# A transformer layer on eight cores: a fourth raw weight place, keys after the second block of four, mirrored blocks copied first, own rows loaded one by one, squares first in the last tile

## The chip, the cores and the metric

One Trainium2 chip; the same program runs on its eight cores, each on its own rows, with no exchange between them. Each core has TensorE (PE: matmuls; PEld: its weight loads), VectorE (DVE), ScalarE (ACT), GpSimd (POOL) and SyncE (SP, which here issues every DMA). The time is device microseconds of the slowest core. The kernel before takes 2823.44 us, the median of 3 runs (2820.42 to 2824.25).

## What is computed

Input x is 2 sequences of 8192 rows of 1024, in float32. With `rms` and `ln` over the last axis:

```
h = rms(x)*g1;  q,k,v = h@Wq, h@Wk, h@Wv          # 8 heads of 128
o = causal linear attention in chunks of 128       # o_i = sum_{j<=i} (q_i.k_j) v_j
a = x + (rms(o)*go) @ Wo
a = a + (silu(rms(a)*g2 @ Wgate) * (rms(a)*g2 @ Wup)) @ Wdown     # 4096 wide
y = ln(x + a)
z = ln(y + gelu((y@U1)@V1 + b1) @ U2 @ V2 + b2)    # rank 256, 4096 wide
```

## The kernel before

Every matmul is split for precision: an operand is kept as a first part and the rest in the narrower format that TensorE reads, and a product is two matmuls (`product`, lines 374 and 375). So each operand that comes out of PSUM costs one ScalarE copy (first part) and one VectorE operation (`second`, L1117, or `rest`, L1121: the rest), and each weight chunk costs one ScalarE copy (`split_hi`, L797, 1024 columns) and one GpSimd subtraction (`split_lo`, L328).

Each core owns 2048 rows. **The prefix.** The attention state that the earlier rows leave is wanted first. The kernel reads the 6144 rows before its own (zeros where there are none) in 12 groups `g` of 512, each as 4 blocks `c` of 128 plus a fifth load of one of the own blocks of the later tiles, which is only squared. A block is squared and scaled, split into a pair (`y1` on ScalarE L838, `y2` on VectorE L1155), and multiplied with itself into the Gram matrix, 12 pieces a group, only the upper triangle (`PIECES`). VectorE adds the pieces up in `vt` (L1147). In the last group the pieces are followed by transposes that give the lower triangle (`CLOSE`, `SYM`); ScalarE copies these blocks to their mirrored place (`mirror(m)`, L882, ten of them) and makes the first part of each row of blocks (`row_pair(kc)`, L877) once VectorE has scaled it (`row_scaled`, L1189). Then the state is Wk^T G Wv: a first product with Wv (lines 489 and 491, "wv","s"), whose first chunk waits for the evacuation of each PSUM bank that `CLOSE` used, and for VectorE's rows 0 and 1 (`gp2`); then one with Wk, into `ssb`. Between these the own rows of tile 0 are scaled (`turn_in`, L1175) and transposed (`turn_h0`).

**The tiles.** The own rows go through as 4 tiles `t` of 512 rows, all stages in one fixed order on PE: 8 attention heads; Wo; gate and up, 32 columns of blocks `oc`, with the down product of each group of four behind the next group; U1; then V1 and U2 together, 32 blocks `oc`; V2. The V, K and Q products of tile t+1 are put into tile t: V around U1, K into V1/U2 (one `k_unit` of 16 matmuls after each fourth block), Q after V2. In V1/U2 a block is 4 matmuls of V1, GELU on ScalarE (L1086), two VectorE operations (L1418, L1117), and 4 matmuls of U2 two blocks later.

**Weights.** 608 chunks of 512 KB are streamed in the order of `weight_chunks`. A chunk j is loaded by SP into raw place j mod NR (NR = 3) when GpSimd has finished chunk j-NR (`w2`); ScalarE copies it into weight place j mod NS (NS = 6) when PE has finished chunk j-6 (the call `freed(key)` at a fixed point of ScalarE's order lets it go as far as chunk `AT[key]+6`, and waits there for that chunk's event and for the DMA); GpSimd follows. All queues are in order: while ScalarE waits in `freed` for a DMA, the PSUM copies behind it wait too. SP's order is written by hand: `loads(n)` issues all chunks below n, n being a named chunk plus `lead` = NS+NR+1, and between such calls stand the other transfers: b2 and g1 (512 KB each, one row read 128 times) and the own rows of the next tile.

In the heads, ScalarE's order for a head h is: three copies of the scores (L970), for h = 0 the pair of the state (`sp1` L975; VectorE's `sp2`), the root of head h-2, the keys' transposed pair (`kt1` L982; VectorE's `kt2` L1296), `first_o(h-2)` (L959) and `square_o(h-1)` (L963). `mean_square` (L531) on PE waits for the square.

## Time and profile before

| what | value |
|---|---|
| time, median of 3 runs | 2823.44 us |
| the profiled execution, its time | 2823.69 us |
| its span (slowest core, 7) | 2822.2 us |
| spans of the eight cores | 2801.7 to 2822.2 us |
| PE busy, core 7 | 2699.5 us (96%) |
| ACT, DVE, POOL busy | 1299.6, 1167.8, 1627.9 us |
| HBM read by a core | 371.22 MB |

PE is the busiest engine in all 40 slices but the first. In a row of the timeline the numbers are start and duration in us, and in brackets the engine's idle time before it and what ended it. PEclk is the share of full clock granted to TensorE: 1.00 is 2.4 GHz, 0.50 is 1.2 GHz.

### The profile page before, as it was taken

The page shows a single profiled execution, that of the slowest core. Times are in us where ns is not written, and L with a number is a line of the kernel's source. Part 1 is how long each engine was busy: PE and PEld are TensorE (multiplying, and loading weights), DVE is VectorE, ACT ScalarE, POOL GpSimd, SP SyncE. Part 2 cuts the span into 40 slices and gives each one's busy share as a digit, 9 for nine tenths or more (in the row PEclk, how much of TensorE's full clock was granted, in tenths as well). Part 3 has the DMA queues.
Part 4 walks back from the last instruction along what each step waited for, and adds up shares of the span by engine and source line. Part 5 has one row for each costly group of instructions (what it writes and reads, how often), then busy time and mean ns, then how long its engine had stood idle before and what let it go on. Part 6 is the DMA issues. An engine that isn't in the chain of part 4 may idle for free.

```text
span 2822.2 us, 39717 instructions; the slowest of 8 cores (2801.7 to 2822.2 us)
## 1 busy us (share of the span) xinstructions
PE 2699.5 (96%) x12734; PEld 2260.4 (80%) x12734; DVE 1167.8 (41%) x1741; ACT 1299.6 (46%) x1856; POOL 1627.9 (58%) x700
## 2 busy tenths in 40 slices
PE   6998999999999999999999999999999989999987
PEld 5987887888888777788887878788887868888876
DVE  3656215323324565233334564233244653222256
ACT  5663346434334555433434555343335554433344
POOL 2431561676666651776666643766658626766655
PEclk9999999999999999999999999999999999999998
DMA  6551341555454461655544552555445434555532
GB/s 189 187 165 35 112 139 47 137 152 163 139 151 125 143 187 41 158 157 148 146 140 126 145 161 71 164 161 147 138 124 151 141 123 120 158 149 141 150 100 88
DMA packets 448727, 382.18 MB, mean 135 GB/s; under 512 B 11752, under 2 KB 372240, under 8 KB 448528
## 3 DMA queue, kind: packets, MB, share of 16 engines
q1 hardware_dynamic: 448528, 379.65, 46.5%
q8 instruction: 110, 1.80, 0.3%
q14 instruction: 89, 0.73, 0.1%
HBM read 371.22 MB, written 8.39 MB: 135 GB/s over the span
## 4 chain that ended last, share of the span: by engine, by line
PE 79%; issue 5%; ACT 4%; DVE 4%; DMA 4%; POOL 3%; SPq 1%; POOLq 0%; DVEq 0%; ACTq 0%
PE ps L374 38%; PE ps L375 38%; POOL wr L328 2%; DMA raw<-wg 2%; PE ps L379 1%; DMA ht<-xin 1%; PE ps L489 1%; PE ps L491 1%; ACT rh L970 1%; SPq L262 1%; ACT wr L797 1%; POOL ht L344 1%; ACT tmp L953 1%; DVE ps L1262 1%; DVE rq L1117 1%
## 5 line engine op out<-in xcount | busy, mean ns | idle before, releaser
L328 POOL TENSOR_TENSOR wr<-raw,wr 128x1024 fp32r<-128x1024 f32 x608 | 1470.6, 2428 | 1102.4 <-ACT wr L797 1101.8
L797 ACT ACTIVATE wr<-raw 128x1024 fp32r<-128x1024 f32 x608 | 636.3, 1055 | 556.2 <-PE ps L375 369.7
L374 PE MATMUL ps<-rk,wr 128*128 128x512 f32 (+1 forms) x2256 | 845.0, 379 | 31.6 <-DVE rk L1117 19.7
L375 PE MATMUL ps<-rk,wr 128*128 128x512 f32 (+1 forms) x2256 | 841.4, 378 | 0.0
L374 PE MATMUL ps<-wr,rq 128*128 128x512 f32 x1344 | 530.1, 394 | 4.2 <-DVE rq L1117 2.4
L375 PE MATMUL ps<-wr,rq 128*128 128x512 f32 x1344 | 525.1, 391 | 0.0
L374 PEld LDWEIGHTS ps<-rk,wr 128*128 128x128 f32 x2256 | 429.0, 190 | 113.6 <-issue 36.7
L375 PEld LDWEIGHTS ps<-rk,wr 128*128 128x128 f32 x2256 | 429.0, 190 | 76.9
L1361 DVE TENSOR_TENSOR ps<-vt,ps 128x512 f32<-128x512 f32 x128 | 89.1, 696 | 582.7 <-PE ps L375 535.0
L374 PEld LDWEIGHTS ps<-wr,rq 128*128 128x128 f32 x1344 | 253.7, 189 | 60.1 <-issue 7.9
L375 PEld LDWEIGHTS ps<-wr,rq 128*128 128x128 f32 x1344 | 253.6, 189 | 54.4 <-issue 2.2
L1117 DVE SCALAR_TENSOR_TENSOR rq<-rq,ps 128x512 fp32r<-128x512 f32 x304 | 208.9, 688 | 203.2 <-ACT rq L1032 147.7
L1351 DVE SCALAR_TENSOR_TENSOR xt<-ps,xt 128x512 f32<-128x512 f32 x256 | 176.7, 691 | 221.7 <-PE ps L375 221.2
L374 PE MATMUL ps<-rq,wr 128*128 128x512 f32 x512 | 201.7, 394 | 13.1 <-DVE rq L1117 11.4
L1032 ACT ACTIVATE rq<-ps 128x512 fp32r<-128x512 f32 x128 | 76.3, 596 | 278.6 <-DVE ps L1361 278.6
L374 PE MATMUL ps<-rh,wr 128*128 128x512 f32 x512 | 200.5, 392 | 1.7 <-DVE rv L1121 1.7
L375 PE MATMUL ps<-rq,wr 128*128 128x512 f32 x512 | 200.9, 392 | 0.0
L375 PE MATMUL ps<-rh,wr 128*128 128x512 f32 x512 | 200.2, 391 | 0.0
L1029 ACT ACTIVATE vt<-ps 128x512 f32<-128x512 f32 x128 | 76.2, 596 | 140.2 <-PE ps L375 140.0
L374 PEld LDWEIGHTS ps<-rq,wr 128*128 128x128 f32 x512 | 96.9, 189 | 37.1 <-issue 17.3
L1086 ACT ACTIVATE ps<-ps,b1c 128x512 f32<-128x512 f32 x128 | 83.7, 657 | 86.0 <-PE ps L375 86.0
L1418 DVE TENSOR_SCALAR rq<-ps 128x512 fp32r<-128x512 f32 x128 | 88.5, 691 | 68.3 <-ACT ps L1086 68.2
(128 smaller groups left out, 3286.4 us busy)
## 6 DMA issues: line engine op xcount, KB each, us to landing
raw<-wg SPq DMA_DIRECT2D x128, 512.0 KB, 4.5
raw<-wu SPq DMA_DIRECT2D x128, 512.0 KB, 4.5
raw<-wd SPq DMA_DIRECT2D x128, 512.0 KB, 4.1
ht<-xin SPq DMA_DIRECT2D x60, 512.0 KB, 4.8
raw<-wv SPq DMA_DIRECT2D x40, 512.0 KB, 4.1
raw<-wk SPq DMA_DIRECT2D x40, 512.0 KB, 4.2
raw<-u SPq DMA_DIRECT2D x40, 512.0 KB, 4.0
raw<-v SPq DMA_DIRECT2D x40, 512.0 KB, 4.2
```

The source lines that it names most:

```text
L262: sp.dma_start(tile[:, a:a + 1024], bass.AP(xin, row * D, [[D, 128], [1, D]])).then_inc(*up(name, *event))
L328: gp.tensor_sub(cols(wr, s + 1024, 1024), cols(raw, r, 1024), f32(wr, s, 1024)).then_inc(*up("w2", j))
L374: pe.matmul(out, cols(left, lo[0], 128), cols(right, ro[0], n), start=first, stop=False)
L375: return pe.matmul(out, cols(left, lo[0] + lo[1], 128), cols(right, ro[0] + ro[1], n), start=False, stop=last)
L797: s.activation(cols(wr, (j % NS) * 2048, 1024), cols(raw, (j % NR) * 1024, 1024), AF.Copy, scale=CW).then_inc(*up("w1", j))
L1029: s.activation(cols(vt, sg_at[oc % 2], 512), ps[oc % 2][:, :], AF.Silu, scale=64.0).then_inc(*up("silu", t, oc))
L1032: s.activation(cols(rq, (oc % 8) * 1024, 512), ps[2 + oc % 2][:, :], AF.Copy, scale=SIXTY4).then_inc(*up("m1", t, oc))
L1086: s.activation(bank, bank, AF.Gelu_apprx_tanh, bias=b1c[:, oc:oc + 1], scale=4096.0).then_inc(*up("gelu", t, oc))
L1117: v.scalar_tensor_tensor(dst, first, -63.0, src, ALU.mult, ALU.add).then_inc(*up(name, *event))
L1351: v.scalar_tensor_tensor(a, ps[4 + (c % 2 if g < NG - 1 else half)][:, :], 4096.0, a, ALU.mult, ALU.add).then_inc(*up("down", t, g, half, c))
L1361: v.tensor_tensor(bank, cols(vt, sg_at[oc % 2], 512), bank, ALU.mult).then_inc(*up("m", t, oc))
L1418: v.tensor_scalar(cols(rq, a, 512), bank, SIXTY4, None, ALU.mult).then_inc(*up("hid1", t, oc))
```

## The change

The diff has six edits. (1) NR is 4: a fourth raw place; the tile `spare` goes, and the two-sided temporary `h0_tmp` uses `ssb` for block 0 and `tmp` for blocks 1 to 3, so that `turn_in(0, c)` waits for the transposes of block c-1, and `turn_in(0, 3)` moves behind the state of head 1. (2) In tiles 0 to 2, in V1/U2, the unit of keys stands after blocks 1, 5, ..., 25 instead of 3, 7, ..., 27 (the last one stays at the end); the chunk of Wk is loaded ahead of that of V1, and on ScalarE `freed("u2")` stands before `key`. (3) ScalarE copies mirrored blocks 6 to 9 in a row, and only then makes rows 3 to 7. (4) The four own blocks of tile 0 are loaded one in each of the groups 2 to 5 instead of four in group 2, and the small transposes of b1 and g1, with VectorE's copies of them, move behind the first piece and the first four `y2`. (5) For head 0 the state pair (`sp1`, `sp2`) stands behind `kt1`, `kt2`. (6) In the last tile `square_o(h-1)` stands before `first_o(h-2)`.

```diff
-NR = 3
+NR = 4
...
         for i in range(8):
+            if t + 1 < NT and i < 7:
+                columns("wk", (t + 1,), i, D, ("pe_k", t + 1, i))
             out.append((("v1", t, i), "v1", i * 512, [[INTER, 128], [128 * INTER, 2], [1, 512]], ("pe_v1", t, i * 4 + 3)))
-            if t + 1 < NT:
-                columns("wk", (t + 1,), i, D, ("pe_k", t + 1, i))
             out.append((("u2", t, i), "u2", i * 512 * RANK, [[RANK, 128], [128 * RANK, 4], [1, RANK]], ("pe_u2", t, i * 4 + 3)))
+        if t + 1 < NT:
+            columns("wk", (t + 1,), 7, D, ("pe_k", t + 1, 7))
...
-        spare = sbuf("spare", 1024)
...
-            return spare[:, 0:1024] if c % 2 == 0 else tmp[:, 1024:2048]
+            return ssb[:, 0:1024] if c == 0 else tmp[:, 1024:2048]
...
+                if 2 <= g < 2 + CPT:
+                    rows(xt, (g - 2) * 1024, PRE + (g - 2) * 128, "dma_x%d" % (g - 2), 0)
                 if g == 2:
-                    for c in range(CPT):
-                        rows(xt, c * 1024, PRE + c * 128, "dma_x%d" % c, 0)
                     sp.wait_ge(*on("small", 1))
...
             for g in range(NPG - 1):
                 for p in range(NP):
+                    if g == 0 and p == 1:
+                        small()
...
-                    if t + 1 < NT and oc % 4 == 3 and oc < IC - 1:
+                    if t + 1 < NT and oc % 4 == 1 and oc < IC - 4:
                         k_unit(t + 1, oc // 4)
...
-            for kc in range(3, KC - 1):
-                mirror(kc + 3)
+            for m in range(6, len(SYM)):
+                mirror(m)
+            for kc in range(3, KC):
                 row_pair(kc)
-            row_pair(KC - 1)
...
-                    if h == 0:
-                        s.wait_ge(*on("pe_q", t, H - 1))
-                        s.wait_ge(*on("state", t - 1 if t else "s", H - 1))
-                        s.activation(cols(rh, sp_at, 1024), ssb[:, :], AF.Copy, scale=SIXTY4).then_inc(*up("sp1", t))
                     if h >= 2:
                         root(h - 2)
...
                         s.activation(cols(rh, kt_at, 512), ps[6][:, :], AF.Copy).then_inc(*up("kt1", t, h))
+                    if h == 0:
+                        s.wait_ge(*on("pe_q", t, H - 1))
+                        s.wait_ge(*on("state", t - 1 if t else "s", H - 1))
+                        s.activation(cols(rh, sp_at, 1024), ssb[:, :], AF.Copy, scale=SIXTY4).then_inc(*up("sp1", t))
+                    if t + 1 == NT and h >= 1:
+                        square_o(h - 1)
                     if h >= 2:
                         first_o(h - 2)
-                    if h >= 1:
+                    if t + 1 < NT and h >= 1:
                         square_o(h - 1)
...
+                    if oc % 4 == 1:
+                        if oc > 4:
+                            freed("u2", t, oc // 4 - 1)
+                        if t + 1 < NT and oc < IC - 4:
+                            key(t + 1, oc // 4)
                     if oc % 4 == 3:
                         freed("v1", t, oc // 4)
-                        if t + 1 < NT and oc < IC - 1:
-                            key(t + 1, oc // 4)
-                    if oc % 4 == 1 and oc > 4:
-                        freed("u2", t, oc // 4 - 1)
...
+                freed("u2", t, 7)
                 if t + 1 < NT:
                     key(t + 1, H - 1)
-                freed("u2", t, 7)
...
                         v.tensor_copy(cols(rh, kt_at + 512, 512), ps[7][:, :]).then_inc(*up("kt2", t, h))
+                    if h == 0:
+                        v.wait_ge(*on("sp1", t))
+                        second(cols(rh, sp_at + 1024, 1024), f32(rh, sp_at, 1024), ssb[:, :], "sp2", t)
```

## Rows read from the trace of the kernel before

**Rows 1.** The page, busy time of each engine, share of span, instructions.
```profile
PE 2699.5 (96%) x12734; PEld 2260.4 (80%) x12734; DVE 1167.8 (41%) x1741; ACT 1299.6 (46%) x1856; POOL 1627.9 (58%) x700
```

**Rows 2.** The cores: span, mean granted clock.
```profile
core 3: 2801.7 us, clock 0.987
...
core 7: 2822.2 us, clock 0.983
```

**Rows 3.** Who PE waited for: us in total, times, longest.
```profile
PE ps L374 <- DVE rq L1117: 27.9, 13, 4.5
PE ps L374 <- DVE rk L1117: 19.7, 9, 7.3
```

**Rows 4.** Stretches: length, busy (x) of PE, PEld, DVE, ACT, POOL, clock, DMA.
```profile
937.48:944.74 7.26, 7.26 (x34) 6.01 (x32) 4.14 (x6) 4.49 (x6) 4.48 (x3) 1.00 0.55 170
...
247.00:253.80 6.80, 3.22 (x7) 2.17 (x8) 6.80 (x7) 3.80 (x7) 0.00 (x0) 0.50 0.00 1
...
892.10:895.50 3.40, 3.40 (x9) 2.66 (x10) 1.88 (x4) 3.40 (x6) 2.57 (x2) 0.50 0.75 229
```

**Rows 5.** Timeline of the first group: start, duration, instruction, idle before it.
```profile
17.11 3.01 POOL L344 TENSOR_SCALAR ht<-ht,sm 128x1024 f32<-128x1024 f32 x1 [2.52 <-DVE rq L1155]
...
22.75 0.77 PE L374 MATMUL ps<-rq 128*128 128x512 f32 x1 [2.19 <-DVE rq L1155]
```

**Rows 6.** Timeline of the second and third group.
```profile
41.75 3.45 SPq L262 DMA_DIRECT2D xt<-xin  x4
...
58.88 1.06 ACT L824 ACTIVATE tmp<-ht 128x1024 f32<-128x1024 f32 x1 [11.87 <-DMA ht<-xin]
...
64.98 0.77 PE L374 MATMUL ps<-rq 128*128 128x512 f32 x1 [1.53 <-DVE rq L1155]
```

**Rows 7.** Timeline of the end of the prefix.
```profile
242.96 2.35 DVE L1117 SCALAR_TENSOR_TENSOR rk<-rq,vt 128x1024 fp32r<-128x1024 f32 x2
...
249.89 0.37 ACT L882 ACTIVATE vt<-ps 128x256 f32<-128x256 f32 x1
...
250.40 0.77 PE L489 MATMUL ps<-wr,rq 128*128 128x512 f32 x1 [7.48 <-ACT vt L882]
```

**Rows 8.** Timeline of head 0 of tile 1.
```profile
1047.06 1.23 DVE L1117 SCALAR_TENSOR_TENSOR rh<-rh,ssb 128x1024 fp32r<-128x1024 f32 x1
...
1047.59 0.63 PE L379 MATMUL ps<-ident,rk 128*128 128x128 f32 x4 [0.74 <-ACT rh L982]
```

**Rows 9.** Timeline of gate and up in tile 1, where b2, g1 and rows load.
```profile
1162.32 6.56 SPq L262 DMA_DIRECT2D vt<-xin  x2
1168.99 1.64 SPq L257 DMA_DIRECT2D raw<-wg  x1
...
1180.15 1.06 ACT L797 ACTIVATE wr<-raw 128x1024 fp32r<-128x1024 f32 x1 [6.07 <-DMA raw<-wg]
...
1182.74 0.76 PE L374 MATMUL ps<-rk,wr 128*128 128x512 f32 x1 [4.36 <-DVE rq L1117]
```

**Rows 10.** Timeline of tile 0 between the last down product and U1.
```profile
886.19 1.06 ACT L797 ACTIVATE wr<-raw 128x1024 fp32r<-128x1024 f32 x1 [2.05 <-DMA raw<-wv]
...
891.98 0.64 PE L374 MATMUL ps<-rk,wr 128*128 128x512 f32 x1 [1.88 <-DVE rk L1117]
```

**Rows 11.** Timeline of V1/U2 in tile 0.
```profile
921.04 0.47 PE L374 MATMUL ps<-rq,wr 128*128 128x512 f32 x1 [2.73 <-DVE rq L1117]
...
926.86 0.60 ACT L928 ACTIVATE rk<-ps 128x512 fp32r<-128x512 f32 x1 [2.00 <-PE ps L375]
...
931.40 1.06 ACT L797 ACTIVATE wr<-raw 128x1024 fp32r<-128x1024 f32 x1 [0.24 <-PE ps L375]
932.36 0.64 ACT L1086 ACTIVATE ps<-ps,b1c 128x512 f32<-128x512 f32 x1
...
933.11 0.69 DVE L1418 TENSOR_SCALAR rq<-ps 128x512 fp32r<-128x512 f32 x1 [0.37 <-ACT ps L1086]
```

**Rows 12.** Timeline of the heads in the last tile.
```profile
2296.87 0.60 ACT L959 ACTIVATE rq<-ps 128x512 fp32r<-128x512 f32 x1 [0.96 <-DVE ps L1262]
```

More of the change, by code:

```diff
@@ L1159, in dve_program @@
                             add_piece(g - 1, p)
+                if g == 0:
+                    small()
             def turn_in(t, c):
@@ L1164, in turn_in @@
                     if c >= 2:
-                        v.wait_ge(*on("pe_h", 0, c - 2, 1))
+                        v.wait_ge(*on("pe_h", 0, c - 1, 1))
                     v.wait_ge(*on("rown"))
@@ L1227, in dve_program @@
                     turned(0, 1)
-                    turn_in(0, 3)
                 for h in range(half * 4, half * 4 + 4):
@@ L1232, in dve_program @@
                     if half == 0 and h % 2 == 1:
+                        if h == 1:
+                            turn_in(0, 3)
                         turned(0, 2 + h // 2)
@@ L1286, in dve_program @@
                         second(cols(rh, a + 1280, n), f32(rh, a, n), ps[A_BANK[h][bank]][:, 0:n], "a2", t, h, bank)
-                    if h == 0:
-                        v.wait_ge(*on("sp1", t))
-                        second(cols(rh, sp_at + 1024, 1024), f32(rh, sp_at, 1024), ssb[:, :], "sp2", t)
                     if h >= 1 and t + 1 < NT:
@@ L1420, in dve_program @@
                     second(cols(rq, a + 512, 512), f32(rq, a, 512), bank, "hid2", t, oc)
-                    if t + 1 < NT and oc % 4 == 3 and oc < IC - 1:
+                    if t + 1 < NT and oc % 4 == 1 and oc < IC - 4:
                         key(t + 1, oc // 4)
```

26 lines of the change are left out of this document (14 added, 12 removed).

## The prediction

> **What bounds the kernel now.** I read the busy times first, then the spans of the cores, who PE waited for, the granted clock by stretch, and last the timeline around each wait of PE. PE is busy 2699.5 of 2822.2 us [rows 1, 2], and the diff takes no matmul away. So only its 122.7 us of idle time can go, and what the low clock costs beside it. The waits are few: 13 of them, 27.9 us, end with a VectorE pair in `rq`, 9 of them, 19.7 us, with one in `rk` [rows 3], the others are single. The clock is low for a few stretches only, each beginning at such a wait. One of 3.40 us holds 9 matmuls [rows 4], where at full clock 32 (the 34 of the row count two cut by its edges) take 7.26 us, 0.227 us each; 3.40 us would hold 15. A stretch of 3.4 us so costs (15 - 9) x 0.227 = 1.4, say 1.5 us, and one of 6.8 us twice that, 3 us. I add this by itself, since it need not go with the wait.
>
> All is worked out on core 7, against its profiled execution: span 2822.2 us, time 2823.69 us, so 1.5 us lie around the span; that time is 0.25 us above the median of the runs.
>
> **Start and own rows.** Today VectorE can't make its first `y2` before b1 is in, transposed and copied; POOL's fourth scaling waits 2.52 us for that `y2` [rows 5], and PE begins its steady run at 22.75. With the copies behind the four `y2` this wait goes: that is worth up to 2.5 us, and nothing if the third group is late anyway. There the four own blocks and g1 (5 transfers of 512 KB) are issued from 41.75, ahead of the next group's first block; ScalarE waits 11.87 us for that block, until 58.88, and the `y1` of the two blocks behind it are late: PE waits twice, the second time 1.53 us until 64.98 [rows 6]; the first wait is 2.94 us. Three of five transfers leave this place. The block comes at the end of six; at 11.87 us for six, each is some 2 us, so it lands 6 us earlier. PE reaches the third group 2.5 us earlier from the start. The later of the two decides: PE passes this place by 64.98 - 6 = 59.0 instead of 64.98. The low stretch of 6.8 us there (3 us) goes half: 6 + 1.5 = **7.5 us**. Bounds: 4.5 (the two waits alone) and 9.9. The moved loads are one more 512 KB transfer in each of groups 3 to 5, at their end; no weights load before group 4, so I cost them nothing; if one is in the way it costs a transfer, 2 us.
>
> **Mirrored blocks.** PE waits 7.48 us, until 250.40, for a mirror copy that ended at 250.26 (249.89 + 0.37) [rows 7]. It stands behind `row_pair(4)`, which waits for VectorE. With the four copies in a row they are done some 2 us after 243; what is late next is `gp2(1)`, the second of VectorE's two operations of 2.35 us from 242.96, so 245.31 [rows 7]. PE starts near 245.4, 5.0 us earlier. VectorE has no idle time between 242.96 and 257, so its later rows come as they did, and the product needs rows 2 and 3 only after 32 matmuls of 0.227 us, at 252.7, which VectorE's next four operations of about 1.2 us (done at 250) meet. The low stretch 247.00 to 253.80 held 7 matmuls [rows 4], so most of it lay over the wait; with PE running it would cost more. I take 5.0 us and nothing for the clock: **5 us**, bounds 2 (a whole low stretch now falls on matmuls) and 7.5 (the wait whole). `turn_in(0, 3)`, now behind the state of head 1, may hold the transposes of block 3 by some tenths; I put 0 to 1 us against it in the range.
>
> **Head 0.** In tiles 0 to 2 the transposes of head 1 wait 0.74 us for `kt1` [rows 8] and then 0.82 us for `kt2`, which stands behind `sp2` (1.23 us). Moved ahead, `kt1` is 1 us earlier and `kt2` 1.2 us earlier. `sp2` then ends 0.7 us later, near 1049, when the transposes and the state product (8 short matmuls) before its reader have just run, so it doesn't decide. Of 1.56 us some 0.5 stays: 3 x 1.0, and one of the two low stretches that stand there: 3 + 1.5 = **4.5 us**. Bounds 0 (`sp2` takes the place of `kt2`) and 7.7.
>
> **Fourth raw place, gate and up.** In tiles 0 to 2 SP issues b2, g1 and two row blocks (the row blocks take SP 6.56 us to issue) [rows 9], and only then the next chunk of weights, at 1168.99. ScalarE waits for it until 1180.15, and behind that wait stand the `m1` of a block, VectorE's `m2`, and PE: 4.36 us [rows 9]. In tile 0 it is 2.55, in tile 2 4.46 us. The four transfers start when GpSimd finishes the chunk 6 behind the last named one, with NR = 3 as with 4, because `lead` grows with NR; so they start at the same time, but one more chunk is already issued. The wait of ScalarE then falls one chunk later in its order. PE uses a chunk in 16 matmuls, 3.63 us, and a `silu` stands there instead of an `m1`, which saves the VectorE operation of 0.7 us: 3.6 + 0.7 = 4.3 against 4.36 and 4.46. So the three waits (11.4 us) go but for 0.2, and three low stretches of 3.4 us with them (4.5). **15.5 us** on core 7, bounds 4 (the transfers that were delayed are only delayed elsewhere, and the stretches stay) and 17. What hides the rest is the six weight places, 6 x 3.63 us of PE's work. But this is core 7's bad luck: the faster cores lose less there (core 3's span is 2801.7 [rows 2]).
>
> The trace has the 512 KB of a chunk take about 11 us behind the burst. The Trainium skill ("DMA: Bandwidth & Descriptors", section "Anatomy of one DMA", a fit for GpSimd's path) gives 2.0 us fixed plus bytes over 436 GB/s, which would be an estimate of 3.2 us for one and 8.0 us for five in a row; the trace's wait is longer, and by the skill's number the three waits would hardly be there today. I go by the trace. The same page says that all issuers share the same 16 DMA engines: a further place adds no bandwidth. That speaks for the lower bound.
>
> **Fourth raw place, V.** After the last down product ScalarE copies three chunks that are in, and waits for the fourth, and at 886.19 for the fifth (2.05 us); the copies of x2 behind these waits are late, and PE waits 1.88 us at U1 [rows 10]; 2.04 and 1.72 in tiles 1 and 2. With four in, everything behind comes one load earlier: the waits of ScalarE are 3.1 us apart (883.08, 886.19), more than PE's wait. What is late next is PE's own V product. 5.6 us and one low stretch [rows 4]: **7 us**, bounds 0 and 8.5.
>
> **Keys in V1/U2, the part that cuts both ways.** Gain: PE waits 2.73 us for the first hidden pair, until 921.04 [rows 11], in each of tiles 0 to 2. The unit of keys (3.63 us) now stands in this hole: 8.2 us, and 6.8 + 3.4 us of low clock that begin there in tiles 1 and 2: 4.5 us. Cost: from block 5 on ScalarE has `freed("u2")` between the GELU of block 4i+1 and the key, and the event that it waits for, the U2 product of block 4i-1, is now issued by PE behind the unit of keys. Count from T, when PE has issued the keys. U2 takes 0.91 us; ScalarE sees it 0.26 us after its last issue (as the split at 931.40 shows), at T + 1.17. Then the split: the next instruction starts 0.96 later (931.40 to 932.36); the key: 0.50 (926.86 to 927.36, start of the split behind it); the split of `wk`: 0.96. So the GELU of block 4i+2 starts at T + 3.59. VectorE starts 0.75 later (932.36 to 933.11), its two operations and the hop to PE take 0.79 + 0.69 + 0.14: T + 5.96 [rows 11]. PE wants that pair after six parts of four matmuls, at T + 6 x 0.907 = 5.44. It waits 0.52 us, a wait that the trace of before does not have. Blocks i = 1 to 6, three tiles: 18 x 0.52 = 9.4 us. Net 8.2 + 4.5 - 9.4 = **3.3 us**, bounds -3 (the low stretches stay) and 12.7 (no new wait). Six block pairs without keys at the end of a tile cost nothing: the last tile runs all of them so without a wait. `freed("u2", 7)` before the last key gives a weight chunk 3.6 us earlier to V2, where PE has no wait: 0.
>
> **Squares first.** In the last tile PE waits 1.2 us a head for the square. But ScalarE idles 0.96 us before `first_o` [rows 12], waiting for VectorE's scaling, and the loop closes over masks, scores, root, scaling, `first_o` and pair, 5.3 us a head. The square is only filled into that idle time; PE's next product still waits for the pair. The wait moves from `mean_square` to the product: 0, bounds -1 and +3.
>
> **Sum.** 7.5 + 5 + 4.5 + 15.5 + 7 + 3.3 = 42.8 us on core 7: 2780.9. The slowest core decides. Others start at up to 2815 and have less to lose in gate and up (4 to 10 us instead of 15.5): 2815 - 34 = 2781 as well, and among eight cores near 2781 the slowest will be a little above. I put 1.5 us for it: **2782 us**.
>
> **Rivals.** (A) The burst only moves: the fourth place helps V and not gate and up, and the new waits take their 9.4 us. Then 42.8 - 11.5 = 31: 2793. For it: the same bytes pass the same queue. Against: the walk above, and PE has chunks in hand. (B) The count of 0.52 is wrong and there is no new wait, ScalarE being ahead: 2782 - 9.4 = 2773. Against it: every term is a row; for it, a few tenths decide. (C) Slower: the new wait of keys brings the low clock with it. It recurs each 11.4 us, and if each of the 18 took a stretch of 6.8 us (3 us), the cost is 18 x 3.5 = 63 us against gains of 52 with the low stretches elsewhere also kept (-12): 2823.7 - 40 + 63 = 2847. It decides from about 2.2 us per occurrence. For it: at head 0 two waits of 0.8 us within 2 us are followed by a low stretch in two of three tiles. Against: waits of 0.6 to 1.2 us elsewhere mostly aren't. (D) The gains are eaten by what follows, other waits growing, so that nothing much shows: 2820, within 0.2% (5.6 us). Nothing in the timeline speaks for it but that each place was weighed by itself.
>
> **How the numbers follow.** Forecast 0.56, A 0.18, B 0.15, C 0.05, D 0.03, other 0.03. The bounds of single parts added in squares give about 11 us either way around 2782: 2770 to 2793 as the likeliest case's own range, which takes in most of A and B. Eight in ten: 2769 to 2801. Within 0.2% of 2823.4 is what a measurement of this kernel can't tell from no change: faster 0.91, same 0.04, slower 0.05.
>
> **What would show it.** PE's waits at 62/65 gone or under 2; PE's first matmul of the state product near 238; no wait at U1; none at the first U2; a wait of about 0.5 us ended by VectorE's `rq` every 11.4 us in V1/U2, 18 of them (none: B); in gate and up the wait under 1 us (over 2: A); last tile unchanged. The prediction is wrong if PE's idle time falls by less than 20 us.

## The result, and the profile after

The changed kernel takes 2779.44 us, the median of 8 executions (2776.77 to 2781.24); beside it the kernel before took 2823.84. The ratio is 0.9852, 95% interval 0.984 to 0.9865. The forecast was 2782.0, range 2769 to 2801.

The experiments bring many more executions of the kernel before and of the changed one, and below they are told by two figures: the time, and the **mean core**, which is the mean of the eight spans. Both are means over the executions in which no core's mean granted clock was under 0.981, since in some executions of most of the kernels the clock of two or four cores drops and the time is longer. The kernel before then takes 2816.7 us, with a mean core of 2805.5 and 20.9 us between its fastest and its slowest core (17 executions); the changed kernel 2779.1, 2773.3 and 9.8 (9 executions). So 32.2 of the 37.6 us come from shorter work on every core, and 5.4 from cores that lie closer together. From execution to execution a mean core varies by 0.7 to 2.6 us (standard deviation), so a difference of two mean cores over as few executions as here is good to about 1 us. The profiled execution on which the prediction rests has a mean core of 2811.2 us (the eight spans of its result; two of them are [rows 2]), 5.7 above that kernel's usual one.

The page of the changed kernel, busy time by engine:

```profile
PE 2687.8 (97%) x12734; PEld 2246.6 (81%) x12734; DVE 1163.6 (42%) x1741; ACT 1291.5 (46%) x1856; POOL 1621.9 (58%) x700
```

Against [rows 1] PE has the same 12734 matmuls and is busy 11.7 us less: that is low clock that went. With a span of 2779.1 it is idle 91.3 us instead of 122.7, 31.4 less. Together they are the 43.1 us of this core.

Its cores, span and mean granted clock, against [rows 2]:

```profile
core 2: 2768.4 us, clock 0.990
...
core 7: 2779.1 us, clock 0.989
```

Who PE waited for in the changed kernel (total, times, longest), against [rows 3]:

```profile
PE ps L375 <- DVE rq L1123: 17.8, 29, 3.4
...
PE ps L375 <- DVE rk L1123: 14.1, 6, 7.3
...
PE ps L375 <- DVE vt L1155: 3.9, 1, 3.9
...
PE ps L492 <- DVE rk L1123: 2.6, 1, 2.6
```

The pairs in `rq` now cost 17.8 us instead of 27.9, but in 29 waits instead of 13: 18 are the new ones of the keys, and most of the long ones are gone. `rk` lost its three waits at U1. The third line stands in no step of the prediction. It is not new, it grew: in the kernel before it is

```profile
PE ps L374 <- DVE vt L1147: 0.7, 1, 0.7
```

and on the mean of the eight cores this wait is 1.9 us before (0.65 to 4.61) and 3.35 us in the changed kernel (1.61 to 4.54). Core 7 of the trace of before had nearly the shortest.

To see where the time went I set each matmul of one trace beside the same matmul of another (**the ledger**). After minus before, by stretch of the program:

| stretch | core 7 | mean of 8 cores | predicted (core 7) |
|---|---|---|---|
| start, own rows (to matmul 400) | -9.6 | -9.5 | -7.5 |
| groups 7 to 11 of the prefix | +4.2 | +1.8 | none |
| mirrors and state stage | -8.3 | -8.6 | -5 |
| head 0, three tiles | -5.9 | -4.5 | -4.5 |
| gate and up, three tiles | -14.8 | -12.7 | -15.5 |
| V at U1, three tiles | -8.0 | -7.3 | -7 |
| keys, three tiles | -1.9 | +0.4 | -3.3 |
| last tile, squares | +1.3 | +1.8 | 0 |
| behind them | 0 | +1.4 | none |

Each row is one pair of executions, and the experiments show which of them can be trusted.

The start of the changed kernel (timeline, against [rows 5, 6]): the first group, then the third group, then the state product behind the mirrors (against [rows 7]).

```profile
18.35 0.77 PE L375 MATMUL ps<-rq 128*128 128x512 f32 x1 [1.53 <-DVE rq L1163]
...
50.55 1.06 ACT L827 ACTIVATE tmp<-ht 128x1024 f32<-128x1024 f32 x1 [6.80 <-DMA ht<-xin]
...
237.51 2.35 DVE L1123 SCALAR_TENSOR_TENSOR rk<-rq,vt 128x1024 fp32r<-128x1024 f32 x2
237.55 1.40 ACT L885 ACTIVATE vt<-ps 128x512 f32<-128x512 f32 x4
...
240.12 0.47 PE L492 MATMUL ps<-wr,rq 128*128 128x512 f32 x1 [2.63 <-DVE rk L1123]
```

ScalarE still waits 6.80 us for the third group's first block, but gets it at 50.55 instead of 58.88, and PE has no wait there at all. The four mirror copies take 1.40 us in a row, and PE starts 0.26 us after VectorE's `gp2(1)` ends at 239.86: the releaser is the one that the prediction named as late next.

Head 0 of tile 1 (against [rows 8]) and the burst of loads in gate and up of tile 1 (against [rows 9]), both of the changed kernel:

```profile
1022.78 1.06 PE L380 MATMUL ps<-ident,rk 128*128 128x128 f32 x8 [0.38 <-DVE rq L1127]
...
1024.17 0.62 ACT L981 ACTIVATE rh<-ps 128x512 fp32r<-128x512 f32 x1
1024.65 1.08 ACT L985 ACTIVATE rh<-ssb 128x1024 fp32r<-128x1024 f32 x1
1024.97 0.60 PE L380 MATMUL ps<-ident,rk 128*128 128x128 f32 x4
...
1026.00 0.63 PE L380 MATMUL ps<-ident,rk 128*128 128x128 f32 x4 [0.43 <-DVE rh L1304]
...
1032.87 0.30 PE L375 MATMUL ps<-rv,rh 128*128 128x128 f32 x1 [0.57 <-ACT tmp L956]
...
1137.75 4.34 SPq L263 DMA_DIRECT2D vt<-xin  x2
1142.19 1.48 SPq L258 DMA_DIRECT2D raw<-wu  x1
...
1155.26 1.06 ACT L800 ACTIVATE wr<-raw 128x1024 fp32r<-128x1024 f32 x1 [8.05 <-DMA raw<-wu]
```

The copy L981 (`kt1`) is ahead of that of the state, L985, and the transposes of head 1 at 1024.97 follow without an idle bracket; their second half waits 0.43 us for `kt2`, and two heads' work later a wait for the root, L956, is 0.57 us where it was 0.20. In the burst the chunk that stands behind the row blocks (its issue begins at 1142.19) still lands 13.1 us later, 11.2 before, and ScalarE waits 8.05 us for it, longer than the 6.07 us of before; but PE works on through 1155. It has one wait in this stage, 1.50 us at 1169.71, where before it had 4.36 and two smaller ones.

### The profile page after: what moved, and what is told of

Read it like the earlier page. It is cut to its first block, busy times and chain, and to the rows that moved or that the text cites. A ratio compares the mean times of both kernels' runs of the same rounds, so it can differ in the third digit from the quotient of the medians.

```text
span 2779.1 us, 39716 instructions; the slowest of 8 cores (2768.4 to 2779.1 us)
## 1 busy us (share of the span) xinstructions
PE 2687.8 (97%) x12734; PEld 2246.6 (81%) x12734; DVE 1163.6 (42%) x1741; ACT 1291.5 (46%) x1856; POOL 1621.9 (58%) x700
## 4 chain that ended last, share of the span: by engine, by line
PE 80%; ACT 6%; issue 5%; DVE 4%; DMA 3%; POOL 2%; SPq 1%; POOLq 0%; ACTq 0%; DVEq 0%
PE ps L375 38%; PE ps L376 38%; DMA ht<-xin 2%; PE ps L380 2%; PE ps L492 1%; PE ps L494 1%; ACT wr L800 1%; ACT tmp L827 1%; DVE rq L1123 1%; DMA raw<-wu 1%; POOL wr L329 1%; ACT rh L973 1%; POOL ht L345 1%; DVE rq L1429 1%; DVE ps L1273 1%
## 5 line engine op out<-in xcount | busy, mean ns | idle before, releaser
L1123 DVE SCALAR_TENSOR_TENSOR rk<-rk,ps 128x512 fp32r<-128x512 f32 x96 | 62.9, 683 | 140.6 <-ACT rk L931 103.0
L375 PE MATMUL ps<-rq 128*128 128x512 f32 (+5 forms) x288 | 99.9, 356 | 20.1 <-DVE rq L1163 16.2
```

The source lines that it names most:

```text
L375: pe.matmul(out, cols(left, lo[0], 128), cols(right, ro[0], n), start=first, stop=False)
L1123: v.scalar_tensor_tensor(dst, first, -63.0, src, ALU.mult, ALU.add).then_inc(*up(name, *event))
```

## The experiments

Every run is the changed kernel with one thing different, but for one that starts from the kernel before.

**1. Three raw places, all else as changed** (`lead` falls with NR, by one).

```diff
-NR = 4
+NR = 3
```

> The changed kernel with three raw weight places instead of four, everything else as changed (the order of the chunks, the keys' place, the mirrors, the own rows). Theory: the fourth place is worth what the prediction says of it and what the traces show: 12.7 to 14.8 us in gate and up, 7.3 to 8.0 us at U1. The time rises by 20 to 23 us, to 2800 to 2802; PE's waits of 2.5 to 4.5 us behind the burst of loads in gate and up return in tiles 0 to 2, and those of 1.7 to 2.0 us at U1. Rival: half of that gain came from the other edits (PE's phase shifted against the loads by the earlier start): then the rise is 8 to 12 us and the waits behind the burst stay under 2 us.

Measured: 2799.1 us (the median of all executions is 2800.75), mean core 2788.7, 18.5 us between the cores. The fourth place is worth 20.0 us in time, 15.4 on the mean core, and the other 4.6 are the cores' distance. The ledger against the changed kernel puts 7.8 us (mean; 6.7 on core 7) into gate and up and 7.4 (8.8) to U1. But cores 4 and 5 of this trace had a granted clock of 0.979 and 0.980; without these two the means are 4.9 and 6.6. Its core 7, gate and up of tile 1:

```profile
1175.16 1.06 ACT L800 ACTIVATE wr<-raw 128x1024 fp32r<-128x1024 f32 x1 [2.01 <-DMA raw<-wg]
...
1178.24 0.47 PE L375 MATMUL ps<-wr,rq 128*128 128x512 f32 x1 [3.15 <-DVE xt L1362]
```

A wait of 3.15 us behind the burst is back. The theory holds in the time, not in the parts: 6.7 and 7.8 are far from the 14.8 and 12.7 of the ledger of before and after. Nor is it back at the same place: before, core 7 waited 4.36 us at matmul 5518 of the program and 0.99 at 5582; here it waits at 5582 only.

**2. The fourth place alone, on the kernel before.**

```diff
-NR = 3
+NR = 4
...
-        spare = sbuf("spare", 1024)
...
-            return spare[:, 0:1024] if c % 2 == 0 else tmp[:, 1024:2048]
+            return ssb[:, 0:1024] if c == 0 else tmp[:, 1024:2048]
```

(and with it `turn_in(0, 3)` behind the state of head 1, and its wait, as in the change.)

> The kernel before (2823.8 us) with the fourth raw weight place alone, and what it needs: the first own block turned by way of ssb instead of the spare tile, with turn_in of block 3 behind the state of head 1. The changed kernel with three places lost 15.4 us on the mean of the cores and 20 us on the slowest, of it 7.9 us in gate and up by matmul index where before and after differ by 12.7. Theory 1 (each part is worth the same whether done first or last): the time falls by 20 to 22 us, to 2802 to 2804, about 8 us of it in gate and up and 6.5 at U1 on the mean of the cores, and the cores lie closer together. Theory 2 (the gains overlap: the rest of the gain in gate and up is shared with the other edits, whoever comes first takes it): it falls by 27 us or more, to under 2797, with 12 us or more of it in gate and up.

Measured: 2798.9 us, mean core 2791.8, spread 11.5: 17.8 us faster in time, 13.7 on the mean core. First or last, the place is worth about the same (13.7 and 15.4; 17.8 and 20.0), so the gains don't overlap in sum. That is theory 1, though its own marks are mixed: the fall is under its 20 us, and gate and up has the 12.6 us of theory 2. For the ledger of this run against the profiled execution of before has some 21 us on the mean and 32.4 on core 7, and 2.1 of the 21 already by matmul 400, where this kernel differs in nothing. Two traces of one execution each, one of them 5.7 us above its kernel's usual mean core, overstate here by half. U1 is worth 7.3 to 7.4 us in every comparison (a table below), which leaves 6.4 to 8.1 of the mean cores' 13.7 and 15.4. So of the 12.7 us of gate and up 6 to 8 are the fourth place, and the rest is most likely that execution; that it was is argued from the means, not shown by a second trace of the kernel before.

**3. Mirror copies between the row pairs again.**

```diff
-            for m in range(6, len(SYM)):
-                mirror(m)
-            for kc in range(3, KC):
-                row_pair(kc)
+            for kc in range(3, KC - 1):
+                mirror(kc + 3)
+                row_pair(kc)
+            row_pair(KC - 1)
```

> The changed kernel with the last four mirror copies between the row pairs again. Theory: the edit is worth the 5 us that the prediction gave it (the wait before the state product 7.5 instead of 2.6 us); what the ledger showed beyond it, 8.3 to 8.6 us, is the low clock that followed the longer wait: the time rises by 5 us, and by up to 8.6 if the low stretches of 13.7 us behind it come back on most cores. Rival: the start is bound by VectorE's row pairs anyway and only 2 to 3 us are lost.

Measured: 2786.3 us, mean core 2779.5: 7.2 and 6.2 worse. The wait is the old one to the hundredth:

```profile
241.34 0.77 PE L492 MATMUL ps<-wr,rq 128*128 128x512 f32 x1 [7.48 <-ACT vt L885]
```

7.48 - 2.63 = 4.85 us of wait, on all eight cores. But the stretch behind it is longer too. From matmul 1000 to 1990 the three traces with the long wait (this one, before, run 2) take 215.7 to 217.2 us on the mean of the cores, the nine others 208.6 to 209.6: a difference of 6.9 us between the averages. The low clock in this stretch is 21.8 to 24.7 us long in the three and 13.2 to 15.4 in the nine. So the edit is worth 6 to 7 us, of which 4.85 are the wait and some 2 low clock that comes with the longer one. The theory's 5 us were short by that; of the 8.3 to 8.6 of the ledger of before and after the rest is the draw of two executions.

**4. The four own blocks loaded together in group 2 again.**

```diff
-                if 2 <= g < 2 + CPT:
-                    rows(xt, (g - 2) * 1024, PRE + (g - 2) * 128, "dma_x%d" % (g - 2), 0)
                 if g == 2:
+                    for c in range(CPT):
+                        rows(xt, c * 1024, PRE + c * 128, "dma_x%d" % c, 0)
```

> The changed kernel with the four own blocks loaded together in group 2 again; the small copies stay behind the four y2. Theory (the prediction: the later of start and loads decides): the wait for the third group's block is back and the earlier start buys nothing, the time rises by 7.5 to 9.6 us, to 2787 to 2789, with PE passing the place at about 65 us again. Rival (they add up): the earlier start is kept, PE passes at 62.5 or earlier, and the time rises by 5 to 7 us.

Measured: 2783.8 us, mean core 2776.3 (two executions only): 4.7 and 3.0 worse. Core 7:

```profile
52.80 1.06 ACT L827 ACTIVATE tmp<-ht 128x1024 f32<-128x1024 f32 x1 [10.05 <-DMA ht<-xin]
...
60.24 0.76 PE L375 MATMUL ps<-rq 128*128 128x512 f32 x1 [3.16 <-DVE rq L1163]
```

PE passes at 60.24, not at 65: ScalarE has the third group's block at 52.80 and not at 58.88, so the loads come earlier with everything else, and the earlier start is kept. The rival is right, they add up. By matmul 400 the mean of the ledger is +5.9 us, but by index 1000 only +3.4: PE's wait near 175 us falls from 3.35 to 1.65 on the mean (core 7: 3.93 to 1.62, and 0.98 behind it). Of what this edit gains at the start, that place takes back almost half.

**5. The small copies and the state's pair in head 0 where they were.**

```diff
+            small()
             for g in range(NPG - 1):
                 for p in range(NP):
-                    if g == 0 and p == 1:
-                        small()
...
+                    if h == 0:
+                        v.wait_ge(*on("sp1", t))
+                        second(cols(rh, sp_at + 1024, 1024), f32(rh, sp_at, 1024), ssb[:, :], "sp2", t)
                     if h >= 1 and t + 1 < NT:
                         add_state(h - 1)
```

(and `sp1` and VectorE's `small()` likewise.)

> The changed kernel with two edits undone that lie far apart in time and are told apart by matmul index: the small copies of b1 and g1 ahead of the first y2 again (the start), and the state's split sp1, sp2 ahead of kt1, kt2 again in head 0. Theory: the copies are worth what is left of the start when the own loads are taken off it, 9.5 - 5.9 = 3.6 us by index 400, and head 0 is worth 4.5 us on the mean of the cores over three tiles (1.1 + 1.9 + 1.5): the time rises by 7 to 8 us, less what the wait at 175 us gives back (up to 2 us). Rival for the start: with the own loads out of the way the third group is no longer late and a later start costs its whole 2.5 us and no more. Rival for head 0: the gain of the ledger was low clock that fell elsewhere; then it is 2 us or less.

Measured: 2786.9 us, mean core 2779.4: 7.8 and 6.1 worse. The copies are 1.3 us by index 400 and 3.4 by index 900; why the loss grows between the two, where nothing is changed, I can't say from one trace. Head 0 is 0.9, 1.3 and 1.1 us in the three tiles, 3.3 in all, with both old waits back (0.74 and 0.81 us). That is between theory and rival, 1.2 us under the ledger. The waits are 2.8 of it on every core; the rest is low clock, which two cores drew here (core 7 twice, so that it lost 6.0).

**6. The keys where they were.**

```diff
-                    if t + 1 < NT and oc % 4 == 1 and oc < IC - 4:
+                    if t + 1 < NT and oc % 4 == 3 and oc < IC - 1:
                         k_unit(t + 1, oc // 4)
```

(and the same on ScalarE and VectorE, with the chunks of `wk` behind `v1` again.)

> The changed kernel with the keys behind blocks 3, 7, ... again and their chunks behind v1, as before. Theory (the ledger of the two traces): the edit as made was worth nearly nothing, 1.9 us on core 7 and -0.4 on the mean of the cores, since the 18 new waits of 0.34 us and the gain at the first U2 (2.73 us in each of three tiles) cancel: the time is within 2 us of 2779.4, the first U2 wait of 2.7 us is back in three tiles, the 0.34 us waits are gone. Rival (the prediction's sum before its new waits): the keys' place is worth more than that because the low-clock stretches of 6.8 and 3.4 us at the first U2 come back with the wait: 2784 or more.

Measured: 2780.2 us, mean core 2773.9: 1.1 and 0.6 worse, the theory. The first U2 wait is back at its old length:

```profile
899.44 0.47 PE L373 MATMUL ps<-rq,wr 128*128 128x512 f32 x1 [2.72 <-DVE rq L1120]
```

The near-zero is two prices that cancel. V1/U2 (from matmul 4254 to 4640 in tile 0, and the same in tiles 1 and 2, added) takes 276.8 to 277.0 us on every core of the changed kernel, with no low clock in it. Here core 7, which has no low clock there either, takes 274.2: without the clock the old order is 2.6 us better. But the seven other cores have stretches of low clock behind the 2.72 us waits, and the mean is 277.7. So the rival's low clock did come back; it just about pays for the 18 waits.

**7. On ScalarE the key ahead of the split behind the U2 product.**

```diff
                     if oc % 4 == 1:
-                        if oc > 4:
-                            freed("u2", t, oc // 4 - 1)
                         if t + 1 < NT and oc < IC - 4:
                             key(t + 1, oc // 4)
+                        if oc > 4:
+                            freed("u2", t, oc // 4 - 1)
```

> The changed kernel (2779.4 us) with one swap: on ScalarE, behind the GELU of block 4i+1, the key copy comes first and the split that waits for the U2 product behind it. In the changed kernel PE waits 0.34 us for VectorE's pair in rq 18 times, one every 11.5 us of V1/U2 in tiles 0 to 2. Theory (the one of the prediction): these waits come of the split that ScalarE does between GELU and key. With the key (0.50 us) first, ScalarE no longer stands idle until the U2 product is seen, and the GELU of block 4i+2 starts about 0.5 us earlier (T + 3.1 instead of T + 3.6): the 18 waits go or fall under 0.1 us, and the time falls by 4 to 6 us, to 2774 to 2775. Rival: the wait is set by VectorE (the pair of the key stands ahead of the hidden pair on it), not by ScalarE's split; then it stays at 0.3 us and the time within 1 us.

Measured: 2770.6 us (median 2770.12, ratio 0.9827, interval 0.9784 to 0.987), mean core 2764.6: 8.7 us better than the changed kernel on the mean core. The ledger has 2.9 us of it in V1/U2 of each tile, in even steps of 0.48 us a block of keys, and V1/U2 is 8.6 to 8.8 us shorter on every core. The 18 waits are gone; the one left there is that of 0.61 us at the end of U2, which all kernels have. The mechanism is the theory's, but its 4 to 6 us were too few. The place in the changed kernel, tile 0, tells why:

```profile
908.57 0.39 PE L375 MATMUL ps<-rq,wr 128*128 128x512 f32 x1
...
909.73 1.06 ACT L800 ACTIVATE wr<-raw 128x1024 fp32r<-128x1024 f32 x1 [3.87 <-PE ps L376]
910.70 0.58 ACT L931 ACTIVATE rk<-ps 128x512 fp32r<-128x512 f32 x1
911.17 1.06 ACT L800 ACTIVATE wr<-raw 128x1024 fp32r<-128x1024 f32 x1
912.12 1.23 ACT L1091 ACTIVATE ps<-ps,b1c 128x512 f32<-128x512 f32 x2
912.88 0.69 DVE L1429 TENSOR_SCALAR rq<-ps 128x512 fp32r<-128x512 f32 x1 [0.81 <-ACT ps L1091]
...
913.78 0.39 PE L376 MATMUL ps<-rq,wr 128*128 128x512 f32 x1
914.51 0.47 PE L375 MATMUL ps<-rq,wr 128*128 128x512 f32 x1 [0.34 <-DVE rq L1123]
```

T, the end of the keys' issue, is 908.57. 24 matmuls follow, one each 0.227 us, so the next could start at 914.01 = T + 5.44; it starts at 914.51 = T + 5.94. The wait costs 0.50 us. The bracket says 0.34, because it counts from the end of the last matmul (913.78 + 0.39 = 914.17), and a matmul's 0.39 us overlaps the next by 0.16. 18 x 0.50 = 9.0 us, where the ledger has 3 x 2.9 = 8.7.

And the same place with the key first:

```profile
909.94 0.60 ACT L931 ACTIVATE rk<-ps 128x512 fp32r<-128x512 f32 x1 [2.96 <-PE ps L376]
...
910.84 2.01 ACT L800 ACTIVATE wr<-raw 128x1024 fp32r<-128x1024 f32 x2 [0.31 <-PE ps L376]
...
912.76 0.64 ACT L1091 ACTIVATE ps<-ps,b1c 128x512 f32<-128x512 f32 x1
```

The key is done in the time in which ScalarE stood idle for the U2 product (it waits 0.31 us for it now, behind the key), and the two splits run in one.

**8. The last tile's squares behind `first_o` again.**

```diff
-                    if t + 1 == NT and h >= 1:
-                        square_o(h - 1)
                     if h >= 2:
                         first_o(h - 2)
-                    if t + 1 < NT and h >= 1:
+                    if h >= 1:
                         square_o(h - 1)
```

> The changed kernel with the last tile's squares behind first_o again, as in the kernel before. By matmul index the last tile's heads lose 1.3 us on core 7 with squares first. Theory 1: the moved square costs these, the time falls by 1 to 2 us and PE's waits in that stretch are the 1.2 us ones before mean_square again, with the final one 2.74 instead of 3.38. Theory 2 (the prediction's: only the idle time is filled, the loop closes over other things): no difference, within 0.5 us.

Measured: 2780.2 us, mean core 2773.8, 0.5 over the changed kernel: no difference that can be told. PE's waits change their place only. In the changed kernel, one head:

```profile
2264.11 1.10 PE L534 MATMUL ps<-tmp,ones 128*128 128x512 f32 x2 [0.22 <-ACT tmp L966]
2265.88 0.47 PE L375 MATMUL ps<-rq,rh 128*128 128x512 f32 x1 [0.67 <-DVE rq L1123]
```

and with the squares behind:

```profile
2263.02 1.10 PE L534 MATMUL ps<-tmp,ones 128*128 128x512 f32 x2 [1.23 <-ACT tmp L966]
2268.34 1.10 PE L534 MATMUL ps<-tmp,ones 128*128 128x512 f32 x2 [1.22 <-ACT tmp L966]
```

The period is 5.32 us in both (2268.34 - 2263.02, and 2269.43 - 2264.11 for the same rows of the changed kernel). The 2.4 us that core 7 gained in this stretch are not the edit: the mean of the cores moved by some 0.1.

**9. The squares of the own rows spread over groups 5 to 8.** The wait that grew stands at 175 us. In the changed kernel:

```profile
162.31 1.06 ACT L870 ACTIVATE tmp<-xt 128x1024 f32<-128x1024 f32 x1
...
166.03 1.06 ACT L870 ACTIVATE tmp<-xt 128x1024 f32<-128x1024 f32 x1
...
168.28 2.42 POOL L329 TENSOR_TENSOR wr<-raw,wr 128x1024 fp32r<-128x1024 f32 x1 [14.45 <-ACT wr L800]
...
170.79 5.78 POOL L345 TENSOR_SCALAR ht<-ht,sm 128x1024 f32<-128x1024 f32 x4
...
172.06 2.21 ACT L841 ACTIVATE rk<-ht 128x1024 fp32r<-128x1024 f32 x2 [3.92 <-POOL ht L345]
173.22 1.25 DVE L1163 SCALAR_TENSOR_TENSOR rk<-rk,ht 128x1024 fp32r<-128x1024 f32 x1 [12.19 <-ACT rk L841]
...
175.20 0.77 PE L375 MATMUL ps<-rq 128*128 128x512 f32 x1 [3.93 <-DVE vt L1155]
```

Four squares, then a split, then GpSimd's own part of it ahead of its scaling: a chain of 8 us, from the end of the squares at 167.1 to PE at 175.20, through three engines, and VectorE, with its adds behind `y2`, idles 12.19 us.

```diff
-                if g == 8:
-                    for c in range(CPT):
+                if 5 <= g <= 8:
+                    for c in range(g - 5, g - 4):
```

> The changed kernel with ScalarE's four squares of the own rows no longer all in group 8 of the state stage but one each behind groups 5 to 8. The changed kernel has a wait of PE of 3.9 us at 175 us (1.6 to 4.5 us over the cores), longer than the 1.7 us of the kernel before, with a low-clock stretch of 6.8 us at it. Theory: the four squares (about 1.2 us each) push group 9's first_y, and so VectorE's adds, behind; spread, each group has room for one, the wait goes to under 1 us and the low stretch with it: 3 to 6 us less, 2774 to 2777. Rival: POOL's two splits of that time hold back its scaling, or the loads of the own blocks moved into groups 3 to 5 make the rows late: then the wait stays over 3 us or turns up again in groups 6 or 7, and the time is within 1 us.

Measured: 2778.6 us, mean core 2772.5, 0.8 better. The theory's cause holds (the wait is at most 0.71 us on all eight cores), its gain does not: waits of about 1 us came in the groups that now had a square,

```profile
143.24 0.47 PE L375 MATMUL ps<-rk 128*128 128x512 f32 x1 [1.02 <-DVE rk L1163]
...
162.32 0.47 PE L375 MATMUL ps<-rq 128*128 128x512 f32 x1 [1.01 <-DVE rq L1163]
```

and the ledger shows 2.8 us lost by index 800 and 4.5 won behind it. So groups 5 to 8 have no room for a square either.

**10. Key first, and the four squares behind the last groups, between the row pairs.**

```diff
+                if kc < 7:
+                    own_square(kc - 3)
```

(in the loop of `row_pair(3)` and on, with the root of the row sums behind it; the block in group 8 goes.)

> The changed kernel with the key ahead of the split behind the U2 product (the run u2_after_key, 2770.1 us) and, beyond it, ScalarE's four squares of the own rows between its last row pairs, behind the state stage, instead of in group 8. Spread over groups 5 to 8 they only moved the loss: the wait at 175 us went from 3.9 to under 0.6, but waits of 1.0 us came in groups 7, 8 and 9 and the stage gained 0.5 us on the mean. Theory: ScalarE has no room for them anywhere in the groups, and has it between the row pairs, where it waits for VectorE's operations of 2.35 us each: the wait at 175 us and those that would follow it go (what is left is at most 1 us), the state product starts 3 to 5 us earlier, the time is 2765 to 2767. Rival 1: the wait at 175 us is POOL's (its split ahead of its scaling) and stays over 2 us: 2769 to 2771. Rival 2: the squares hold up gp1 and so the state product: its wait grows from 2.6 to 4 us or more, and the time does not fall.

Measured: 2767.9 us (median of all executions 2769.27, ratio 0.9823, interval 0.9804 to 0.9843), mean core 2761.4: 3.2 better than run 7 on the mean core, 11.9 better than the changed kernel. By the ledger against run 7 it is 4.4 us ahead on the mean at matmul 900 and keeps them through the state stage (2.0 to 2.7 are left at the end; 1.6 go in gate and up, where it drew the longest stage of the ten kernels with four places):

```profile
233.23 0.77 PE L492 MATMUL ps<-wr,rq 128*128 128x512 f32 x1 [2.63 <-DVE rk L1124]
...
235.23 1.04 ACT L901 ACTIVATE tmp<-xt 128x1024 f32<-128x1024 f32 x1
```

The state product's wait is 2.63 still, so rival 2 is out; rival 1 too: GpSimd's split still stands ahead of its scaling (on core 7 at 162.32 and 164.81 us), and the wait is gone on all eight cores. Between 140 and 200 us some cores keep waits of up to 1 us (core 7 none). The time is 0.9 us above the range that I gave, 2.3 by the median of all executions. This is the fastest kernel of the study.

## Why the prediction came out as it did

The total was close, 2779.4 for 2782, and in part by luck. The forecast took 41.7 us off a trace that was 7.0 us above its kernel's usual 2816.7; from there the fall is 37.6. And several terms were off and offset each other. What an edit is worth is read best from its undoing, since that compares several executions of each kernel:

| edit undone | time | mean core | predicted, core 7 |
|---|---|---|---|
| fourth place | +20.0 | +15.4 | 15.5 + 7 |
| mirrors | +7.2 | +6.2 | 5 |
| own rows | +4.7 | +3.0 | 7.5 with the copies |
| copies and head 0 | +7.8 | +6.1 | (copies above) 4.5 |
| keys | +1.1 | +0.6 | 3.3 |
| squares | +1.1 | +0.5 | 0 |
| sum | 41.9 | 31.8 | 42.8 |

The mean cores add up to 31.8, against the 32.2 between before and after. Each has an error of about 1 us, so the sum is not known to better than 2 us; within that the edits are independent.

The twelve traces give the same thing by stage. Each number is the time between two matmuls of the same index, on the mean of eight cores. The last four stages are sums over tiles 0 to 2, with the indices of tile 0.

| stage | traces without its edit | traces with it | predicted, core 7 |
|---|---|---|---|
| start (to 400) | 102.1, 100.0 | 92.3 to 92.9 (one edit back: 98.5, 93.9) | 7.5 |
| mirrors and state (1000 to 1990) | 217.2, 215.7, 215.8 | 208.6 to 209.6 | 5 |
| heads (1990 to 2300) | 169.3, 169.2, 168.1 | 164.7 to 164.9 | 4.5 |
| gate and up (2390 to 4150) | 1145.1, 1140.2 | 1132.1 to 1134.8 | 15.5 |
| V at U1 (4150 to 4254) | 78.0, 78.1 | 70.7 to 70.8 | 7 |
| V1/U2 (4254 to 4640) | 276.3, 278.5, 277.7 | 276.7 to 276.9; key first 268.1, 268.2 | 3.3 |

(The 279.3 us of run 1 in V1/U2 are left out, for its cores 4 and 5.)

- **Start and own rows.** The size by index 400 is right: 5.9 + 1.3 = 7.2 us by the undone edits, 7.5 predicted; of the ledger's 9.5 run 2 shows 2.1 without any of these edits. The step "the later of the two decides" failed: run 4 keeps the earlier start with the loads together. And what was missing is the place that takes it back: the chain of squares, split and scaling in group 8, whose wait grew and cost 4.2 us on core 7 and 1.8 on the mean. The prediction named what was late next for the mirrors, and did not ask it here. Why the wait grew is not shown. PE comes earlier, and the own blocks are now loads of groups 3 to 5, at which the prediction put nothing. The wait is 1.65 to 2.1 us on the mean in the three traces with the own blocks loaded together, and 2.9 to 3.95 in the seven that spread them and leave the squares in group 8; the longest is that of run 5, where PE comes 1.3 us later than in the changed kernel. That speaks for the loads, but no run has PE as early with the loads together.
- **Mirrored blocks.** The wait fell by 4.85, 5.0 was predicted, with the right releaser. The term was short all the same, at 5 for 6 to 7: it put the clock at nothing, and the low clock behind the 7.48 us wait cost some 2 us more than that behind 2.63.
- **Head 0.** 3.3 us for 4.5. A tile had waits of 0.74, 0.82 and 0.20 us, and has 0.43 and 0.57: 0.76 us less, and 0.16 more for the bracket that went (run 7), so 0.92 a tile, 2.8 in three. The two waits aimed at shrank as predicted (1.1 us against 1.0 a tile); 0.37 came back at the root, which no step had. Low clock, predicted at 1.5 us, is 0.5 of the 3.3 in run 5, and some 1.6 of the 4.4 by which the traces of before and run 2 are longer (table): the size of this term is right within what one trace can tell.
- **Fourth place, gate and up.** The mechanism holds: the delayed chunk is still delayed (8.05 us), and it is the place in hand that hides it. The size did not: 6 to 8 us on the mean core instead of 15.5, which the prediction itself called core 7's bad luck. "So the three waits go but for 0.2" failed on this core, as 0.84, 1.24 and 1.50 us stay; the stage is 1131.2 us where nothing waits, and core 7 had 1131.2 to 1136.5 in the ten traces with four places, so that is a draw too. What made up for it is that the time is that of the slowest core: narrowing the cores from 18.5 to 9.8 us is worth 4.6 us. In time the place measured 17.8 to 20.0 us against the 22.5 of its two terms.
- **V at U1.** 7.3 us on the mean of the cores, predicted 7, and no wait there in any kernel with four places.
- **Keys.** The new wait was put at T + 5.96 against 5.44, and measured T + 5.94 against 5.44: right to 0.02 us, though the wait view shows 0.34 and looks like a miss. The wait that went is right too, 2.73 three times. The 4.5 us of low clock were right for this core: its V1/U2 took 278.8 us against 274.2 without low clock, and 276.8 in the changed kernel. On the mean they were 2.1, 4.3 and 3.5 us in the three traces with the keys late. The term that is short is the cost: without the clock the sum gives 9.4 - 8.2 = 1.2 us of loss, and the stage shows 2.6. The matmul behind each one that waited starts 0.08 us late too, in no step of the sum, and 18 x 0.08 = 1.4 us. So 3.3 should have been 1.9 on core 7, as the ledger has it, and 0.6 to 0.7 on the mean.
- **Squares.** 0 predicted, 0.5 measured, which is within the error, with the waits moved to the product as said.
- **The clock.** The terms for it add up to 13.4 us (1.5 + 1.5 + 4.5 + 1.4 for V + 4.5), and PE's busy time on core 7 fell by 11.7. Over the eight cores it fell by 5.2 only. Core 7 of the trace of before was the core with the most low clock (99 us of it, 82 on the mean of the eight), and I took its stretches for the edits'.
- **Rivals.** A (the burst only moves, 2793): no, run 1. B (no new wait, 2773): no, the wait was there; run 7, which takes it away, is at 2770.6. C (the wait brings low clock): no, there is no low clock in V1/U2 on any core of the changed kernel. D: no.
- **The range.** The bounds of the parts, added in squares, give 11 us only towards a faster kernel; towards a slower one they give 16 (11.5 of gate and up, 7 of V, 6.3 of the keys), so that the likeliest case's own range should have been 2771 to 2798.

The Trainium skill ("DMA: Bandwidth & Descriptors", section "Issuing engines are not separate DMA queues") says that all issuers' transfers end up on the same 16 DMA engines, and the prediction took from that that a further place adds no bandwidth. The trace agrees as far as it goes: the chunk behind the burst takes no less time than before, 13.1 us for 11.2. It did not speak for the lower bound, though, since what PE lacked there was a chunk in hand and not bandwidth. The fit that the prediction quoted from that page of the Trainium skill (section "Anatomy of one DMA") would be an estimate of 8.0 us for five transfers in a row; here the row blocks of the burst land a median of 14.3 us after their issue:

```profile
vt<-xin SPq DMA_DIRECT2D x2, 512.0 KB, 14.3
```

## What to carry to other kernels

A wait in PE's idle bracket is not its cost: set the start of the matmul against the start that the issue interval allows (here 0.50 for 0.34), and do the same for each term of a sum that is multiplied by 18. Where an engine gets ahead, ask at the next dense place who is late then; almost half of a gain at 60 us was lost at 175. And one trace's worst core is a draw: a price read off it for a wait on loads or for low clock can be twice that of the edit, while a deeper buffer pays a second time by bringing the cores closer together.

## What the runs showed of the hardware

- Low clock goes with the wait at some places: in V1/U2, with PE's wait of 2.72 us at the first U2 in each tile, 20 of the 24 cores of three traces (before, runs 2 and 6) have stretches of low clock there; with the keys in that hole, none of the 64 cores of eight traces, though 18 waits of 0.50 us stand there in six of them.
- But low clock does not keep to the long waits. The state stage has the same three waits in both traces of core 7, 1.32, 1.63 and 1.75 us, the last of them 1.74 in the changed kernel. In the kernel before the clock fell behind the second (length, busy time of PE, PEld, DVE, ACT, POOL, clock, DMA share, GB/s):

```profile
325.50:339.20 13.70, 13.70 (x61) 13.31 (x61) 1.17 (x4) 4.24 (x4) 9.15 (x5) 0.50 0.37 122
```

  and in the changed one behind the first; the other row is its stretch at the wait of 3.93 us:

```profile
173.20:180.00 6.80, 4.80 (x12) 4.05 (x13) 6.79 (x9) 4.01 (x5) 3.27 (x2) 0.50 0.78 269
275.60:282.40 6.80, 6.80 (x35) 6.80 (x35) 3.05 (x6) 3.20 (x4) 3.65 (x2) 0.50 0.42 115
```

  The two of the state stage begin 1 to 1.5 us behind the wait, and PE is busy all through. Which wait draws one, and whether it is 6.8 or 13.7 us long, differed between these two traces.
- The same 7.48 us wait appeared in two kernels and two executions (250.40 before, 241.34 in run 3; on every core within 0.01): waits on engines repeat to the hundredth, those on loads don't (behind the burst of tile 1, core 7: 4.36 before, 3.15 with three places, 1.50 changed).
